# Triangle stage: every second fp32 tile of images 2 to 4 normalised by VectorE in place of ScalarE

**Trace summary.** The page is one execution under the profiler, slowest core; times in us unless marked ns, Lnnn a source line. Parts: engine busy times, 40 slices in busy tenths (PEclk is TensorE's granted clock), DMA queues, the critical chain, the costliest instruction groups (busy, mean ns, idle before and its releaser), DMA issues. The chain is left out here.

```text
span 2727.5 us, 49628 instructions
## 1 busy us (share of the span) xinstructions
PE 2383.6 (87%) x16276; PEld 1653.6 (61%) x16276; DVE 1878.8 (69%) x3588; ACT 1646.2 (60%) x3084; POOL 1013.9 (37%) x1052
## 2 busy tenths in 40 slices
PE   4999999677747767663899999999996999999999
PEld 1333333233315555452788888888885888888887
DVE  6667756566656666668577677776766777777777
ACT  2666666455547867762777877778775333333333
POOL 1222221000014857657433333333330444444444
PEclk9999999899978988887999999999998999999999
DMA  8788755799953757657233333333333223323231
GB/s 290 235 247 245 229 159 143 283 376 372 377 163 108 270 185 261 218 174 265 108 125 138 138 135 111 123 138 138 138 112 125 97 104 115 114 105 115 100 119 54
DMA packets 283659, 481.11 MB, mean 176 GB/s; under 512 B 15922, under 2 KB 149570, under 8 KB 269250
## 3 DMA queue, kind: packets, MB, share of 16 engines
q1 hardware_dynamic: 150066, 412.71, 43.1%
q10 hardware_dynamic: 133520, 67.51, 8.9%
HBM read 292.34 MB, written 168.95 MB: 169 GB/s over the span
## 5 line engine op out<-in xcount | busy, mean ns | idle before, releaser
L1584 PE MATMUL lstm_z<-lstm_hs,lstm_wr 128*128 128x256 f32 x2048 | 485.8, 380 | 0.0
L1584 PEld LDWEIGHTS lstm_z<-lstm_hs,lstm_wr 128*128 128x128 f32 x2048 | 370.3, 191 | 42.9
L1739 POOL TENSOR_TENSOR lstm_xl<-lstm_xn,lstm_xh 128x512 f16<-128x512 f32 x128 | 176.4, 1379 | 452.0 <-ACT lstm_xh L1636 452.0
L1626 ACT ACTIVATE lstm_z<-lstm_z,lstm_bias 128x256 f32<-128x256 f32 x768 | 320.3, 442 | 25.3 <-PE lstm_z L1584 7.9
L1673 DVE TENSOR_TENSOR lstm_prod<-lstm_z,lstm_cell_gate 128x512 f32<-128x512 f32 x256 | 176.9, 691 | 218.9 <-ACT lstm_cell_gate L1626 218.9
L1578 PE MATMUL lstm_z<-lstm_xh,lstm_wh 128*128 128x256 f16 x1024 | 279.7, 273 | 13.2 <-POOL lstm_xl L1739 13.2
L1578 PE MATMUL lstm_z<-lstm_xl,lstm_wh 128*128 128x256 f16 x1024 | 279.7, 273 | 0.0
L1578 PE MATMUL lstm_z<-lstm_xh,lstm_wl 128*128 128x256 f16 x1024 | 279.7, 273 | 0.0
L544 PE MATMUL dw_gate<-dw_xe,dw_vt 128*64 128x512 f32 x512 | 242.5, 596 | 25.4 <-DMA dw_xo<-dw_xe 21.6
L544 PE MATMUL dw_gate<-dw_xo,dw_vt 128*64 128x512 f32 x512 | 242.6, 596 | 0.0
L544 PE MATMUL dw_val<-dw_xe,dw_vt 128*64 128x512 f32 x512 | 241.0, 593 | 0.0
(11 more groups left out here) (288 smaller groups left out, 6587.5 us busy)
## 6 DMA issues: line engine op xcount, KB each, us to landing
dw_xq<-in_x_quads_dram SPq DMA_DIRECT2D x32, 1152.0 KB, 8.5
tri_xin<-x SPq DMA_DIRECT2D x72, 512.0 KB, 3.7
hf<-dw_bt ACTq DMA_DIRECT2D x64, 512.0 KB, 4.5
mix_hin<-hf SPq DMA_DIRECT2D x64, 512.0 KB, 5.6
mix_xin<-in_x_mix_dram SPq DMA_DIRECT2D x64, 512.0 KB, 6.7
lstm_xin<-x SPq DMA_DIRECT2D x32, 1024.0 KB, 8.8
lstm_xres<-x SPq DMA_DIRECT2D x32, 1024.0 KB, 7.0
x<-lstm_xout SPq DMA_DIRECT2D x32, 1024.0 KB, 5.0
```

The lines of the kernel that those rows point to most:

```text
L1584: return nc.tensor.matmul(z[q][r % 2][:, g * N:(g + 1) * N], wr[:, GATE_W[g], :], hs[:, q, :], start=False, stop=True, skip_group_check=True)
L1626: return nc.scalar.activation(out, z[q][s][:, g * N:(g + 1) * N], fn, bias=bc[:, GATE_W[g]:GATE_W[g] + 1], scale=DESCALE)
L1739: nc.gpsimd.tensor_tensor(xl[:, k, b, :], xn[:, b, :], xh[:, k, b, :], ALU.subtract).then_inc(xl_done, 1)
```

**Timings so far.**

- time, median of 3 runs (lowest to highest): 2732.57 us (2730.63 to 2734.11)
- the profiled execution: its time: 2729.18 us
- its span: 2727.5 us
- TensorE (PE) busy: 2383.6 us, 87%
- VectorE (DVE) busy: 1878.8 us, 69%
- ScalarE (ACT) busy: 1646.2 us, 60%
- GpSimd (POOL) busy: 1013.9 us, 37%
- fp32 tiles of the triangle stage by VectorE (image 1): 32, first start 802.5 us, last 854.8 us
- fp32 tiles of the triangle stage by ScalarE (images 2 to 4): 96, first start 868.5 us, last 1186.7 us

**Task.**

```python
def _L1_conv_ref(x, Wa1, ba1, ..., Wz, bz):
    a = sigmoid((x @ Wa1 + ba1) * (x @ Wa2 + ba2))
    b = sigmoid((x @ Wb1 + bb1) * (x @ Wb2 + bb2))
    g = sigmoid(x @ Wg + bg)
    z = einsum('bikc,bkjc->bijc', a, b)
    return g * (_ln(z, ln2_g, ln2_b) @ Wz + bz)

x = x + _L1_conv_ref(_gn(x), ...)
```

**Modification.** In images 2 to 4 ScalarE writes xn only for the first tile of each slot (u = 0). VectorE writes the second one with a tensor_scalar (multiply, then add) of the same operands, at three places: at the start of a group for that group's slot 1, ahead of its first output; between its third and fourth output for the next group's slot 0; and, for the first group of the next image, between the low parts of b and the layer norm. A semaphore of its own, odd_xn_done, counts the odd tiles of all four images, and xn_done the even ones; the loads of xin and GpSimd's subtractions wait accordingly. The last group and the last image are taken out of their loops. ScalarE's order is otherwise as it was.

```diff
@@ block.sync
                 def load(i, k):
                     sp.wait_ge(hi_done, i * (2 * PT) + (k - 1) * PT)
-                    sp.wait_ge(xn_done, i * (2 * PT) + (k - 1) * PT)
+                    sp.wait_ge(xn_done, i * PT + (k - 1))
+                    sp.wait_ge(odd_xn_done, i * PT + (k - 1))
                     sp.dma_start(halves_of(xin[:, k, :]), dram_tiles(x1, i, k)).then_inc(x_in[k], 16)
...
@@ block.gpsimd, low
                     pool.wait_ge(hi_done, T + 1)
-                    pool.wait_ge(xn_done, T + 1)
+                    pool.wait_ge(odd_xn_done if tt % 2 else xn_done, b * (TILES // 2) + i * PT + (tt // 2 + 1))
...
@@ block.scalar, hi
-                        if not own:
+                        if not own and u == 0:
                             nc.scalar.activation(halves_of(xn[:, k * PT + u, :]), slot_tile(xin, k, u), ACT.Identity,
                                                  bias=shift, scale=scale).then_inc(xn_done, 1)
...
@@ block.vector
+                def odd_norm(b, i, k):
+
+                    dve.wait_ge(lo_done, b * TILES + (i * (2 * PT) + (k - 1) * PT))
+                    dve.wait_ge(x_in[k], b * (16 * NB) + i * 16 + 16)
+                    scale = coef[:, bass.ds(b, 1), 0:1].rearrange("c a s -> c (a s)")
+                    shift = coef[:, bass.ds(b, 1), 1:2].rearrange("c a s -> c (a s)")
+                    nc.vector.tensor_scalar(halves_of(xn[:, k * PT + 1, :]), slot_tile(xin, k, 1), scale, shift,
+                                            ALU.mult, ALU.add).then_inc(odd_xn_done, 1)
+
-                def batch(b, first=False):
-                    def tiles(i, start):
+                def batch(b, first=False, last=False):
+                    def tiles(i, start, ahead=True):
 
                         if first:
                             first_norm(i, 0, start)
                             first_norm(i, 1, start)
+                        elif not start:
+                            odd_norm(b, i, 1)
                         for tt in range(2 * PT):
                             if not first:
                                 leave(b - 1, i, tt, start)
...
                             if tt == 1 and not start:
                                 group(b, i - 1)
+                            if tt == 2 and ahead and not first:
+                                odd_norm(b, i + 1, 0)
                     tiles(0, True)
-                    with dve.Fori(1, NB) as i:
+                    with dve.Fori(1, NB - 1) as i:
                         tiles(i, False)
+                    tiles(NB - 1, False, False)
...
                     rest_of_b(b)
+                    if not last:
+                        odd_norm(b + 1, 0, 0)
+                        odd_norm(b + 1, 0, 1)
                     normalise(b)
```

More of the change, by code:

```diff
@@ L942, in stage_triangle @@
         stored = [n.sem(f"stored{k}") for k in range(2)]
+        odd_xn_done = n.sem("odd_xn_done")
         (hi_done, xn_done, lo_done, g_summed, g_done, p_summed, half_done, prod_done, ab_done, ah_done, al_done,
@@ L1012, in _ @@
                 sp.wait_ge(hi_done, B * TILES)
-                sp.wait_ge(xn_done, B * TILES)
+                sp.wait_ge(xn_done, B * TILES // 2)
+                sp.wait_ge(odd_xn_done, B * TILES // 2)
                 load_end(0)
@@ L1407, in first_norm @@
                         nc.vector.tensor_scalar(halves_of(xn[:, k * PT + u, :]), slot_tile(xin, k, u), coef[:, 0, 0:1],
-                                                coef[:, 0, 1:2], ALU.mult, ALU.add).then_inc(xn_done, 1)
-                def batch(b, first=False):
-                    def tiles(i, start):
+                                                coef[:, 0, 1:2], ALU.mult, ALU.add
+                                                ).then_inc(odd_xn_done if u else xn_done, 1)
+                def odd_norm(b, i, k):
[7 more added lines that the diff above has]
+                    def tiles(i, start, ahead=True):
                         if first:
@@ L1432, in batch @@
                     rest_of_b(b)
+                    if not last:
+                        odd_norm(b + 1, 0, 0)
+                        odd_norm(b + 1, 0, 1)
                     normalise(b)
-                batch(0, True)
-                with dve.Fori(1, B) as b:
+                batch(0, first=True)
+                with dve.Fori(1, B - 1) as b:
                     batch(b)
+                batch(B - 1, last=True)
                 def end_add(m, u):
```

**Estimate beforehand.** The prediction took a ring between ScalarE and VectorE to bound the kernel, with GpSimd's limit 17.8 us below. Dropping ScalarE's tile gives 17 us, VectorE's tile costs 13, so 4 us less: 2728.5 us, between 2719 and 2738.

**After the run.** Change in run time: +0.48%.

The kernel became slower. Its median is 2744.15 us (2738.85 to 2747.63, 5 runs) against 2731.83 us for the kernel before on the same chip (2730.63 to 2734.11, 5 runs): a ratio of 1.0048, 95% interval 1.0032 to 1.0063, or 12 us. The profiled execution has a span of 2737.1 us, 9.6 us more than before. In a later set of ten runs, beside 19 of the kernel before, the same kernel had a median of 2740.2 us, a ratio of 1.0042 (1.0027 to 1.0056).

The account below looks back on a forecast made before the run.

Parts of the forecast that it names:

- a ring between ScalarE and VectorE: Images 2 to 4: a chain from ScalarE's halving through VectorE's outputs and back, without waits for anything else, closes the period.
- The forecast's period of about 10.5 us: Images 2 to 4: GpSimd's 9.78 us of operations a group plus 0.74 us idle before the adds.
- ScalarE's tile ahead of the halving: In the ring on ScalarE: dropping this fp32 tile saves about 0.71 us in 24 groups, 17 us.
- the tile ahead of a group's first output: On VectorE at a group's start: the added tile of 0.53 to 0.71 us falls into 1.75 us of idle time.
- the tile in the ring: On VectorE between third and fourth output: the added tile costs 0.62 us in 21 groups, 13 us.
- The risk: VectorE's 21 tiles beside GpSimd average 1.1 us, cost 23 us and end near 2739 us; chance of slower 0.17.
- no other step of the ring changes: Rest of the ring: no cost counted; ScalarE's other dropped tile runs beside VectorE's split and only lengthens ScalarE's wait.
- The sum: Whole kernel: 17 us go over 24 groups and 13 us come over 21, 4 us less.

Follow-up runs that it names:

- summing tile: Against the changed kernel, VectorE's tile between third and fourth output also sums its row into a spare column: 2734.86 us, ratio 1.0018 to the kernel before.

**Why the prediction was wrong.**

The main cause: VectorE's operations in the ring that sets the pace of a group are held until the GpSimd operation under way has ended. The ring is a chain of waits between ScalarE and VectorE: ScalarE halves a projection, VectorE multiplies, splits a and makes its third and fourth output, and behind that ScalarE's gate and its tiles lead to the next halving. VectorE's fp32 tile between the third and the fourth output, 0.52 us when free, took 1.17 to 1.57 us in 14 of 21 cases; it lengthened its stretch by 0.89 us a group, while the tile taken from ScalarE shortened the ring by 0.69 us. A further 0.33 us came from the split of a, which was held in the same way. With the tile in this place as the only change the kernel took 2754.57 us, with only the other half of the change 2720.98, against 2730.11 before. With an operation of 0.67 us in the tile's place that is never held, it took 2732.63.

- **That a ring between ScalarE and VectorE closes the period, with GpSimd near its limit but not at it: right.** When only the tile outside the ring went to VectorE, the time fell by 0.33%, with GpSimd's operations as long as in the slower kernel. In the kernel after, GpSimd's operations fill 4 x (1.331 + 1.195) = 10.1 us of a period of 11.51. The forecast's period of about 10.5 us was too short, though: it was 10.96, since the sum counted only GpSimd's idle time ahead of its adds and not that ahead of its subtractions (59.6 us, part of it between two images).
- **That ScalarE's tile ahead of the halving gives 0.71 us a group: right.** The stretch that holds it shrank by 0.69 us.
- **That the tile ahead of a group's first output falls into idle time: right for the change.** There the product still waited for ScalarE. With that half alone the kernel was 9 us faster than before, but the stretch shrank by only 0.47 us, since VectorE's own operations and a wait for a store then ended last.
- **That the tile in the ring costs 0.62 us, 13 us in all: too small; this is the first step that failed.** Its range of 0.53 to 0.71 us was the minimum and median of image 1. In images 2 to 4 the 21 tiles in the ring sum to 23.2 us by their durations in the timeline, 1.10 us each (21.3 us in the second profile of the same kernel), and the stretch grew by 0.89 us (0.78). The risk was named, with just this mean and 2739 us as its end, but as the less likely case: GpSimd was busy for 69.2 of 80 us between 895 and 975 us of the kernel before, in image 2, so being held was the likely case.
- **That no other step of the ring changes: the second step that failed, and it weighs as much.** The second operation of the split had a median of 0.43 us before, mostly because GpSimd then stood for ScalarE's fp32 tile; it became 1.28 us. In the runs that went with ScalarE's tile ahead of the halving: the median was 1.17 us with the half that drops it, and 0.43 us with the half that keeps it. But the two operations of the split together took longer (2.08 in place of 1.75 us; 1.95 in the second profile) only where ScalarE dropped both tiles; in either half alone they took 1.78 and 1.81. In the half that drops ScalarE's tile the first operation, which in its long cases ends 0.14 to 0.16 us behind GpSimd's, got shorter by about as much as the second got longer. Why both together cost more was not taken apart.
- **The sum.** Predicted: -17 and +13, 4 us less, over 24 and 21 groups. Over the 18 measured periods the same terms would be -12.8 and +11.2; measured were -12.4 (0.69 a group), +16.0 (0.89) and +5.9 (0.33), which with the 0.02 of the first stretch are 9.9 us more. So the tile's size misses 4.8 us and the split, which the sum put at nothing, 5.9; in the second profile 2.9 and 3.6. The median was 12 us higher, outside the range.

How the 0.89 us divide: an operation that is not held still costs 0.44 us (statistics) or 0.57 us (summing tile) in this place, so the hold itself is 0.3 to 0.45 us a group, or 0.2 to 0.35 by the 0.78 us of the second profile.

**What to carry to other kernels.**

When work moves to VectorE, look up not only its shortest duration but with what GpSimd is doing beside it: an operation whose maximum is two or three times its minimum, and whose long cases end a fixed time behind a GpSimd operation, has to be costed held wherever GpSimd is busy. Put such operations where VectorE would wait anyway, and keep them out of the ring that sets the period; here half of the change, the half in the idle place, makes the kernel 0.33% faster, and the other half loses 0.84%. And when one engine is made faster, ask whose gap it fills: here a gap in which GpSimd stood for ScalarE had let the split's second operation run in 0.43 us, and without it the operation took 1.28.

**What was not expected of the hardware.**

- A VectorE operation of 0.52 us became up to 1.57 us, and one of 0.42 us 1.28 us in the median, with the long ones ending 0.27 to 0.29 us behind the end of GpSimd's operation. The profile books that wait as busy time of VectorE, not as idle time.
- An operation that is slower when alone was cheaper in this place: statistics of 0.67 us, or a tensor_scalar with a sum of 0.78 us, kept their time in all 21 cases, with an operation of GpSimd under way at about half of the starts.
